# Each third round's halves added by VectorE, in the first half of quarters 2 to 4

**Profile.** How to read it: one execution, slowest core, us unless ns; L and a number is a source line. 1 busy time by engine, 2 the same in 40 slices (tenths; PEclk the granted TensorE clock), 3 DMA queues, 4 the chain that set the end, 5 groups by cost and what they waited for, 6 DMA issues and landing times.

```text
span 1279.4 us, 15067 instructions
## 1 busy us (share of the span) xinstructions
PE 1213.6 (95%) x6016; PEld 427.6 (33%) x6016; DVE 935.3 (73%) x840; ACT 84.5 (7%) x137; POOL 756.9 (59%) x767
## 2 busy tenths in 40 slices
PE   1379999999999999999999999999999999999999
PEld 0123333333333333333333333333333333333333
DVE  0248888989854688898864578988885568899970
ACT  0000000000100000000010000000011000000001
POOL 6777757577643567776763447777764355773310
PEclk9879999999999999999999999999999999999999
DMA  3244359998955789998995569999995477998840
GB/s 85 61 131 110 84 133 202 217 199 190 226 127 125 162 183 204 205 209 189 221 204 108 126 150 208 206 219 196 203 213 126 109 172 174 214 197 201 187 108 0
DMA packets 74684, 210.56 MB, mean 165 GB/s; under 512 B 20020, under 2 KB 20404, under 8 KB 60536
## 3 DMA queue, kind: packets, MB, share of 16 engines
q0 software_dynamic: 36176, 135.31, 54.7%
q1 hardware_dynamic: 38304, 74.15, 18.4%
q10 hardware_dynamic: 136, 0.14, 0.0%
HBM read 76.35 MB, written 0.01 MB: 60 GB/s over the span
## 4 chain that ended last, share of the span: by engine, by line
PE 85%; POOL 6%; DMA 4%; DVE 2%; issue 2%; DVEq 0%; ACT 0%; POOLq 0%
PE u L517 49%; PE z_ps L543 19%; PE x_ps L554 6%; POOL nat L358 6%; PE x_ps L496 3%; PE u L512 3%; DMA w_sb<-in_w_chunks 2%; DVE prod L473 2%; PE u L554 2%; PE x_ps L560 2%; DMA prod<-prod 1%; PE u L519 1%; PE u L611 1%; PE x_ps L566 0%; POOL prod L378 0%
## 5 line engine op out<-in xcount | busy, mean ns | idle before, releaser
L473 DVE TENSOR_TENSOR prod<-u,emb_t 128x1024 f32<-128x1024 f32 x720 | 835.2, 1218 | 227.9 <-PE u L519 225.3
L517 PE MATMUL u<-q_sb,w_sb 64*128 64x512 f32 x1520 | 735.1, 613 | 3.9 <-DMA w_sb<-in_w_chunks 2.9
L519 PE MATMUL u<-q_sb,w_sb 64*128 64x512 f32 x1520 | 735.5, 614 | 0.0
L358 POOL DMA_INDIRECT nat<-in_tbl,ids_sb x640 | 618.3, 966 | 197.1 <-issue 194.2
L517 PEld LDWEIGHTS u<-q_sb,w_sb 64*128 64x128 f32 x1520 | 262.1, 187 | 415.2 <-issue 248.5
L543 PE MATMUL z_ps<-prod,four 128*32 128x512 f32 x1952 | 272.3, 600 | 2.8 <-DVE prod L484 1.5
L519 PEld LDWEIGHTS u<-q_sb,w_sb 64*128 64x128 f32 x1520 | 262.1, 188 | 0.0
L374 POOL DMA_DIRECT2D prod<-prod x109 | 105.8, 971 | 252.4 <-DVE prod L473 233.8
L543 PEld LDWEIGHTS z_ps<-prod,four 128*32 128x32 f32 x1952 | 52.5, 108 | 171.7 <-issue 97.6
L496 PE MATMUL x_ps<-ident,nat 128*128 128x128 f32 x320 | 55.3, 298 | 56.8 <-DMA nat<-in_tbl,ids_sb 56.8
L394 ACT ACTIVATE q_sb<-x_ps 128x512 f32<-128x512 f32 x80 | 47.8, 598 | 648.6 <-PE x_ps L496 623.5
(11 more groups left out here) (24 smaller groups left out, 136.9 us busy)
## 6 DMA issues: line engine op xcount, KB each, us to landing
prod<-prod POOLq DMA_DIRECT2D x109, 1024.0 KB, 8.4
w_sb<-in_w_chunks SPq DMA_DIRECT2D x160, 320.0 KB
emb_t<-q_sb SPq DMA_DIRECT2D x288, 64.0 KB
nat<-in_tbl,ids_sb POOLq DMA_INDIRECT x640
w_sb<-in_w SPq DMA_DIRECT2D x1, 1792.0 KB, 7.9
w_sb<-in_w SPq DMA_DIRECT2D x1, 512.0 KB, 8.4
ids_sb<-in_ids SPq DMA_DIRECT2D x1, 240.0 KB, 4.4
z_t<-in_dense_t ACTq DMA_DIRECT2D x4, 32.0 KB, 2.0
```

Source lines behind the costliest of these rows:

```text
L358: nc.gpsimd.indirect_dma_start(out=nat[:, g % NAT_SLOTS, b, f, :], out_offset=None, in_=tables[2 * p + f], in_offset=bass.IndirectOffsetOn ...
L473: nc.vector.tensor_tensor(prod[:, slot, :, :], u[:, j % U_SLOTS, :, :], emb_t[:, g, half:half + 1, :].to_broadcast([P, 2, QB]), ALU.mult). ...
L517: nc.tensor.matmul(u[:, j % U_SLOTS, 0, :], w[0:E, :], q_sb[0:E, q_slot(t, p), :], start=True, stop=True)
L519: nc.tensor.matmul(u[:, j % U_SLOTS, 1, :], w[E:P, :], q_sb[E:P, q_slot(t, p), :], start=True, stop=True).then_inc(u_ready, 1)
```

**Old kernel.**

| | before |
|---|---|
| time, median of 3 (lowest to highest) | 1281.28 us (1280.82 to 1281.7) |
| profiled execution: its own time, its span | 1281.14 us, 1279.4 us |
| TensorE (PE) matmuls busy | 1213.6 us, 95% of the span |
| VectorE (DVE) busy | 935.3 us, 73% |
| GpSimd (POOL) busy | 756.9 us, 59% |
| chain of waits that ended last | PE 85%, POOL 6%, DMA 4%, DVE 2% |

**Computes.**

```python
e = jnp.stack([tbl_0[ids[:, 0]], ..., tbl_39[ids[:, 39]]], axis=1)      # 2048 x 40 x 64
p, q = e[:, rowidx], e[:, colidx]                                         # 780 pairs
z = jnp.einsum('bie,fie,bif->bi', p, param, q)                            # float32
h = jnp.concatenate([z, dense_ctx], axis=1)                               # 2048 x 796
h = jnp.maximum(h @ W_top1 + b_top1, 0.0)                                 # 512
h = jnp.maximum(h @ W_top2 + b_top2, 0.0)                                 # 256
y = h @ W_top3
```

**Modification.** In quarters 2 to 4, for jobs below START[7] = 98, every third round of four jobs, which was left to TensorE's two sets of sums, gets its halves added by VectorE: one tensor_tensor over 128 x 2048 float32, SBUF with SBUF into SBUF, right after the multiplication of the round's last job. There are seven such rounds in a quarter (they end with jobs 15, 29, 43, 57, 69, 83 and 95), 21 in all. TensorE then sums one half of such a round, four products instead of eight, and waits for a new semaphore ahead of it. The second halves, quarter 1 and GpSimd's additions late in quarter 4 are as before.

```diff
     if i % 3 == 2:
-        return "pool" if t == QUARTERS - 1 and n > START[7] else None
+        if t > 0 and n < START[7]:
+            return "vector"
+        return "pool" if t == QUARTERS - 1 else None
     return "dma"
...
-FOLD_DMA, FOLD_POOL = {}, {}
+FOLD_DMA, FOLD_POOL, FOLD_VECTOR = {}, {}, {}
...
+    elif _who == "vector":
+        FOLD_VECTOR[_j] = len(FOLD_VECTOR)
...
+        vector_folded = sem("vector_folded")
...
+                if j in FOLD_VECTOR:
+                    dve.wait_ge(prod_ready, j + 1)
+                    low, high = PROD_SLOT[j - 3], PROD_SLOT[j - 2]
+                    nc.vector.tensor_tensor(prod[:, low:low + 2, :, :], prod[:, low:low + 2, :, :],
+                                            prod[:, high:high + 2, :, :], ALU.add).then_inc(vector_folded, 1)
...
+                    elif j in FOLD_VECTOR:
+                        pe.wait_ge(vector_folded, FOLD_VECTOR[j] + 1)
```

**After the run.** The kernel needs nearly the same time, 0.33% more.

The changed kernel takes 1285.01 us (median of 10 runs, 1283.91 to 1290.81) against 1281.52 us of the kernel before (10 runs, 1280.82 to 1284.41): the ratio is 1.0033 with a 95% interval of 1.0024 to 1.0042, slower by about a third of a per cent. The profiled execution after took 1286.28 us, its span is 1284.3 us.

A forecast was written before the change was run, and what follows sets the result against it. TensorE was taken to bound the kernel nearly everywhere the change acts. Twelve rounds give about 12 us, nine later ones lose 2 us, so about 10 us comes off 1281.3 us: 1271 us, range 1263.5 to 1278.5.

The forecast's parts named there:

- What a set of sums is worth: Each of 21 rounds drops one set of eight sum matmuls, saving TensorE 0.99 us, 20.8 us in all.
- The three early additions: At jobs 15, 29 and 43 VectorE idles half of the time, so each round should give its 0.99 us.
- The length of the addition: VectorE's added operation over 2048 columns was estimated at 2.29 us, from 681 ns for 512 and 1218 ns for 1024.
- The later additions: Job 57's just fits, saving 0.99 us; at 69, 83 and 95 VectorE becomes the limit, 2 us back over nine rounds.
- The step that failed: For jobs 69, 83 and 95, VectorE's 1.8 to 2.0 us idle in 15 us was set against one 2.29 us addition.
- The ring of three buffers: Too short to hide 2.29 us even where VectorE has room on average; strongest way to slower, chance of slower 0.07.
- way to slower: Twelve later rounds each stall TensorE 2.29 us, nine early ones save theirs: 1288 us; chance of slower 0.07.

**Why the prediction was wrong.**

The forecast was 1271 us, ten less than before; the kernel came out 3.5 us slower, at 1285.01 against 1281.52 us (ratio 1.0033, 1.0024 to 1.0042). The main cause is VectorE's time in the later part of the first halves, from job 57 on: four additions of 2.29 us per quarter stand there in a stretch in which VectorE had too little time left, and TensorE, which may be only three jobs ahead of it, waits. With these four additions of each quarter alone, and none of the three early ones, the kernel took 1293.49 us, 11.7 us more than the 1281.76 us before. With the same twelve additions cut down to 64 columns, so that most of the addition is left out and each takes 0.22 us of VectorE instead of 2.29 us, it took 1275.16 us against 1282.40 us, 7.2 us less than before. The profiled execution after is 4.9 us longer than the one before: 7.7 us are won at the early places, 9.1 us are lost in the stretches from job 57 on, and 3.2 us with TensorE's clock (points 4 and 6).

1. **What a set of sums is worth: nearly right.** The prediction took 0.99 us, the distance from a batch of eight sum matmuls to the next job. Measured is 0.86 us at each of the nine early places. In the kernel before, a batch of sixteen takes 1.85 us to the next job:

```profile
399.36 1.92 PE L543 MATMUL z_ps<-prod,four 128*32 128x512 f32 x16
401.21 0.69 PE L517 MATMUL u<-q_sb,w_sb 64*128 64x512 f32 x1
```

The second set of eight thus adds 0.86 us, and the other 0.13 us of the 0.99 us stand once in a batch, however many sets it has.

2. **The three early additions: right.** The prediction gave them room, because VectorE idles for half of the time among the network's matmuls. With these nine additions alone the kernel took 1273.23 us, 8.5 us less (ratio 0.9934), and 9 x 0.86 us is 7.7 us.

3. **The length of the addition: right.** It was put at 2.29 us by the durations of 512 and 1024 columns, and takes 2291 to 2293 ns. The Trainium skill's page "VectorE: DVE Perf Modes", section "Mode 2×_2P — use both read ports for one tensor", says that a float32 tensor_tensor stays at one element per cycle; by the 0.96 GHz of its section "Specifications" that would be an estimate of 1.04 ns per column. The traces agree: 64 columns take 225 ns and 2048 columns 2291 ns, which is 1.04 ns for each column between.

4. **The later additions: wrong, and this decided the sign.** The prediction said that the addition at job 57 just fits and that those at 69, 83 and 95 fill VectorE up and lose about 0.2 us each, a sum of some 0.3 us gained per quarter. Measured from job 57 to 112, the kernel lost 2.9 us in quarter 2, 3.0 us in quarter 3, and 3.2 us in quarter 4 beside the clock: nine microseconds where the prediction had a gain of one.

The step that failed is how much of VectorE's idle time an addition can use. The prediction read 1.8 to 2.0 us of idle time per 15 us and set all of it against one addition, and it gave job 57 more room than it has. VectorE's idle time in quarter 2 of the kernel before, from the end of job 57's multiplication (456.5 us) to that of job 108's (523.0 us), stands in brackets:

```profile
460.68 6.88 DVE L473 TENSOR_TENSOR prod<-u,emb_t 128x1024 f32<-128x1024 f32 x6 [0.80 <-PE u L519]
468.66 3.49 DVE L473 TENSOR_TENSOR prod<-u,emb_t 128x1024 f32<-128x1024 f32 x3 [1.10 <-PE u L519]
474.15 0.68 DVE L482 TENSOR_TENSOR prod<-u,q_sb 64x512 f32<-64x512 f32 x1 [0.87 <-PE u L514]
480.03 9.25 DVE L473 TENSOR_TENSOR prod<-u,emb_t 128x1024 f32<-128x1024 f32 x8 [0.97 <-PE u L519]
490.15 6.88 DVE L473 TENSOR_TENSOR prod<-u,emb_t 128x1024 f32<-128x1024 f32 x6 [0.87 <-PE u L519]
498.14 1.23 DVE L473 TENSOR_TENSOR prod<-u,emb_t 128x1024 f32<-128x1024 f32 x1 [1.11 <-PE u L519]
499.79 3.49 DVE L473 TENSOR_TENSOR prod<-u,emb_t 128x1024 f32<-128x1024 f32 x3 [0.42 <-PE u L519]
503.56 3.49 DVE L473 TENSOR_TENSOR prod<-u,emb_t 128x1024 f32<-128x1024 f32 x3 [0.28 <-PE u L519]
509.05 0.68 DVE L482 TENSOR_TENSOR prod<-u,q_sb 64x512 f32<-64x512 f32 x1 [0.87 <-PE u L514]
```

That is 7.3 us in 66.5 us, 1.8 us for each of the four additions or 1.6 us in 15 us, so the reading of the idle time was only a little high. But the additions take 8.8 us (2.21 us from the start of each to that of the next operation): the stretch had to grow by 1.5 us even with VectorE never idle. And VectorE is not busy throughout: in the kernel after it still idles 2.2 us, at four of these nine places (0.74, 0.74, 0.42 and 0.28 us, where 1.10, 1.11, 0.42 and 0.28 us were before). They stand where TensorE stops the jobs for something else: the two of 0.74 us behind batches of sums that take 1.85 us, the others behind a group of transposes and a batch of eight sums. At the first of them TensorE had all three buffers full or in VectorE's hands when its batch began, and VectorE was through with them 0.7 us before the next product was done. Together the stretch takes 70.3 us, 3.7 us more; 0.9 us comes back with the sums behind it, and 2.9 us are lost.

Job 57's place alone shows the same: from job 57 to 69 VectorE idled 1.9 us before, which is less than 2.2 us, and 0.7 us of it is still idle after; the stretch grew by 1.1 us.

Had the additions used all of the idle time, the loss would be some 0.7 us per quarter, and by an estimate from these numbers the kernel would take 1281.5 - 7.7 + 2 = 1276 us, inside the forecast range. So the idle time that can't be used, 2.2 us per quarter, is the part that the forecast lacked most. That these holes stay because of TensorE's other work is read from the traces; no run moved the batches or the transposes.

5. **The ring of three buffers was named as the danger, but the block's length was not the main reason.** The prediction's way to slower was that each of the twelve later additions stalls TensorE for its full 2.29 us; its 1288 us came near, but by a slip: it takes off the savings of all 21 rounds where its words give them to the nine early ones, with which the sum is 1281.3 + 27.5 - 8.9 = 1300 us. With each later addition cut into two operations of 1024 columns, two jobs apart, the kernel took 1284.57 us (ratio 1.0017, 1.0007 to 1.0027). VectorE's idle time in that stretch fell from 2.2 to 1.0 us and a loss of 2.9 us to 2.3 us; it was already nearly full.

6. **TensorE's clock, not in the prediction.** In the profiled execution the granted clock fell twice in quarter 4 behind waits of TensorE for VectorE, to means of 0.74 and 0.67 in stretches of 5 us, and a set of eight sums took 1.94 us there instead of 1.06 us. This cost 3.2 us of that execution, which was 1286.28 us. Waits of the same length in quarters 2 and 3, and in all three quarters with the later additions alone, left the clock at 1.00, so such waits are followed by a fall in some cases only; how much of the median it is, no run separates.

**What to carry to other kernels.**

An engine's free time is a budget of the stretch in which the work is put: add up its work over the whole stretch between two places where it is surely ahead, subtract that from the time that the stretch will take *after* the saving on the other engine, and compare with all the work added. Then take off the idle time that will stay: the places where the other engine turns to work that the ring between them is too short to bridge, here 2.2 of 7.3 us. Here the same addition gains 0.86 us among the network's matmuls, where VectorE is half idle, and costs 0.7 to 1.0 us in the stretch behind them (2.9 us for four by the job count, 11.7 us for twelve by the run with these alone); the nine early ones alone make the kernel 0.66% faster. VectorE's busy share of the whole span, 73% before and 76% after, did not show that it had become the limit in that stretch.

**What the runs showed of the hardware.**

An indirect gather that GpSimd begins to issue while VectorE adds SBUF with SBUF is held until the addition is over. GpSimd's timeline in quarter 2 of the changed kernel, beside VectorE's additions from 489.28 to 491.57 us and from 506.91 to 509.20 us:

```profile
489.17 0.97 POOL L364 DMA_INDIRECT nat<-in_tbl,ids_sb  x1 [0.30 <-issue]
490.45 1.95 POOL L364 DMA_INDIRECT nat<-in_tbl,ids_sb  x1 [0.30 <-issue]
...
507.45 2.57 POOL L364 DMA_INDIRECT nat<-in_tbl,ids_sb  x1 [0.30 <-issue]
```

A gather's issue takes 0.94 us as a rule, at most 1174 ns in the kernel before and up to 2939 ns after; in all 653.7 us instead of 618.3 us, 1.7 us per addition. In the trace after, 36 gathers overlap an addition. The 15 that began before it took 0.94 to 1.05 us, as ever. The 21 that began during it, one for each addition, all ended 0.81 to 0.85 us after the addition's end. With the additions cut down to 64 columns no gather took over 1176 ns. The Trainium skill's page "GPSIMD Engine Reference", section "1. Specifications", says that GpSimd shares its SBUF interfaces with VectorE, with contention for VectorE's instructions that have two SBUF inputs; the trace agrees. TensorE did not wait longer for it: 56.8 us for gathers before and 56.9 us after.
